# One group of 28 heads instead of groups of 16 and 12 in front of the expert tiles

**Trace summary.** One profiled execution on the slowest core, in us unless ns is written; L12 is line 12 of the kernel. 1 busy time (PEld: TensorE's weight loads), 2 busy tenths in 40 slices (PEclk: granted clock), 3 DMA queues, 4 the chain that ended last, 5 costly groups with the idle time before them and its releaser, 6 DMA issues.

```text
span 658.0 us, 11026 instructions
## 1 busy us (share of the span) xinstructions
PE 636.8 (97%) x3288; PEld 486.6 (74%) x3288; DVE 498.2 (76%) x1075; ACT 336.9 (51%) x877; POOL 206.4 (31%) x189
## 2 busy tenths in 40 slices
PE   7999998999899998999999999999999899999997
PEld 6888786877778776788778887887787676766443
DVE  4999997998999999998778887778884334700175
ACT  4665554553545553656566655545445574655110
POOL 2002184055128218401700034100600077400472
PEclk7999998999999999899999999999999899999999
DMA  8455758559456445544754447334643399995696
GB/s 235 164 150 161 222 207 265 173 184 300 131 149 215 104 127 185 160 141 134 224 178 155 141 160 246 123 120 146 204 148 113 128 314 394 364 305 182 210 301 218
DMA packets 72376, 127.96 MB, mean 194 GB/s; under 512 B 7616, under 2 KB 24128, under 8 KB 72320
## 3 DMA queue, kind: packets, MB, share of 16 engines
q1 hardware_dynamic: 63168, 97.56, 47.0%
q0 software_dynamic: 8960, 29.37, 12.6%
q10 hardware_dynamic: 192, 0.34, 0.2%
HBM read 79.72 MB, written 47.53 MB: 193 GB/s over the span
## 4 chain that ended last, share of the span: by engine, by line
PE 75%; DVE 13%; issue 5%; DMA 4%; ACT 1%; POOL 0%; DVEq 0%; SPq 0%; ACTq 0%; POOLq 0%
PE y L813 26%; PE h_ps L882 10%; PE o_ps L902 9%; PE xg_ps L863 5%; PE y L954 4%; PE y L927 4%; PE m_ps L837 3%; PE o_ps L813 3%; DVE weighted L1152 3%; DMA weighted<-in_x_turned_dram 2%; PE xg_ps L813 2%; PE t_ps L787 2%; PE h_ps L813 2%; PE t_ps L824 2%; DMA c_row<-in_c_flat_dram 2%
## 5 line engine op out<-in xcount | busy, mean ns | idle before, releaser
L813 PE MATMUL y<-pair,toep 128*128 128x256 f32 (+1 forms) x904 | 238.2, 405 | 0.0
L813 PEld LDWEIGHTS y<-pair,toep 128*128 128x128 f32 x904 | 164.3, 192 | 34.5 <-issue 0.4
L512 POOL TENSOR_TENSOR rstd<-ve,minus_half 128x2 f32<-128x2 f32 (+2 forms) x26 | 26.5, 1018 | 291.9 <-DVE ve L1064 291.8
L882 PEld LDWEIGHTS h_ps<-wa,xg_turned 128*128 128x128 f32 x560 | 71.6, 193 | 29.9 <-issue 28.2
L537 POOL DMA_INDIRECT sorted_rows<-xn,slot_of x56 | 79.7, 1423 | 26.4 <-issue 14.9
L882 PE MATMUL h_ps<-wa,xg_turned 128*128 x560 | 76.7, 280 | 0.4 <-ACT xg_turned L656 0.2
L656 ACT COPY xg_turned<-xg_ps 128x512 f32<-128x512 f32 x70 | 41.2, 588 | 64.8 <-PE xg_ps L863 64.3
L902 PE MATMUL o_ps<-wb,hidden_turned 128*128 x140 | 73.1, 604 | 0.0
L1135 DVE TENSOR_TENSOR weighted<-y,qs 128x320 f32<-128x320 f32 x78 | 38.3, 491 | 42.4 <-PE y L813 41.9
L1152 DVE TENSOR_TENSOR weighted<-weighted 128x768 f32<-128x768 f32 x64 | 61.2, 956 | 10.1 <-issue 7.6
L1147 DVE TENSOR_TENSOR weighted<-weighted 128x768 f32<-128x768 f32 x64 | 61.2, 957 | 1.5 <-ACT weighted L594 1.1
(11 more groups left out here) (151 smaller groups left out, 1050.2 us busy)
## 6 DMA issues: line engine op xcount, KB each, us to landing
xg<-sorted_rows SPq DMA_DIRECT2D x70, 256.0 KB, 3.7
outputs<-yo SPq DMA_DIRECT2D x70, 256.0 KB, 3.3
c_in<-in_c_t_dram SPq DMA_DIRECT2D x32, 352.0 KB, 5.0
x<-in_x_t_dram SPq DMA_DIRECT2D x32, 256.0 KB, 5.4
weighted<-in_x_turned_dram SPq DMA_DIRECT2D x32, 256.0 KB, 3.6
out_dram<-x SPq DMA_DIRECT2D x32, 256.0 KB, 3.9
toep<-padded_taps SPq DMA_DIRECT2D x31, 256.0 KB, 4.5
sorted_rows<-xg SPq DMA_DIRECT2D x23, 256.0 KB, 6.2
```

Source lines behind the costliest of these rows:

```text
L512: nc.gpsimd.tensor_tensor(out, base, minus_half[:, 0:n], ALU.pow).then_inc(done, 1)
L813: product = pe.matmul(unit_ps[bank_of(no)][:, 0:hi - lo], toep[:, h % 2, (r - n) * P:(r - n + 1) * P], pair[:, h % 2, n, lo:hi], start=(n ...
L882: product = pe.matmul(h_ps[:, 0:RANK], xgt[:, n * P:(n + 1) * P], wa_flat[:, bass.ds(offsets[t] + n * RANK, RANK)], start=(n == 0), stop=( ...
```

**Starting point.**

| what | value |
|---|---|
| median of 3 runs | 657.53 us |
| the profiled execution, its own time / its span | 659.95 / 658.0 us |
| busy share PE, VectorE (DVE), ScalarE (ACT), GpSimd (POOL) | 97%, 76%, 51%, 31% |
| 33 to 280 us (convolution without tiles): PE, DVE busy | 235.6, 238.0 of 247 us |
| 280 to 492 us (convolution with tiles): PE, DVE busy | 212.0, 173.7 of 212 us |
| 492 to 612 us (tiles and the steps through all experts): PE, DVE busy | 118.0, 41.2 of 120 us |
| 612 to 658 us: PE, DVE, POOL busy | 42.5, 23.1, 24.5 of 46 us |
| last VectorE operation on a convolution result starts | 510.6 us |
| last tile's output product starts | 610.3 us |

**Computes.**

```python
def conv_attention(k, v, q, ssm_kernel, D):       # k = v = context, q = layernorm(x)
    kv = einsum('bhil,bhjl->bijhl', k_, v_)
    y = irfft(rfft(kv, 1024) * rfft(ssm_kernel, 1024))[..., :512]   # causal convolution, one filter a head
    return einsum('bijhl,bhil->bjhl', y + kv * D, q_)

x = x + conv_attention(...)
h = layernorm(x)                                  # 4096 rows of 512
logits = h / norm(h) @ router_w                   # 8 experts
rw, chosen = top_k(softmax(logits), 2); rw = rw / rw.sum()
x = x + sum_e combine[:, e] * (h @ Wa[e] @ Wb[e]) # 512 -> 128 -> 512
```

**Change tried.**

```diff
-WINDOWS = [16, 12]
+WINDOWS = [28]
```

**Estimate beforehand.** TensorE sets the pace behind the convolution, then GpSimd's gathers: convolution to about 452, tiles 146 and steps 38 us to near 642, gathers from 646 to near 718, then 5, 1.6 and 4 us give 729 us, between 718 and 742.

**Effect.** Change in run time: +9.8%.

The changed kernel takes 720.47 us, median of 4 runs (719.08 to 726.08), beside 657.41 us for the kernel before in the same comparison. The ratio is 1.098, 95% interval 1.093 to 1.103. It is 63 us slower.

A forecast was written before the change was run, and what follows sets the result against it.

The forecast's parts named there:

- a slot without tiles leaves TensorE room: Convolution slots: 13.5 us without tiles, 18.6 with three, so a tile fills idle time and costs only about 1.7 us.
- the convolution ends 58 us earlier: End of the convolution: 11 x 5.1 + 2 = 58 us earlier, last VectorE operation at about 452 instead of 510.6.
- the forecast allowed 2: End of the convolution: the 2 us added to 11 x 5.1 in the 58 us by which it ends earlier.
- 61 tiles at 2.4 us and the small steps of 2.5 heads at 15.2 us follow: Behind the convolution, TensorE setting the pace: 146 us of tiles plus 38 us of steps; last tile ends near 642.
- 6 us in it by which the same sum fell short: Behind the convolution: the same sum for the kernel before falls 6 us short of its 611.
- 56 gathers at 1.25 to 1.33 us follow: Behind the last tile: GpSimd's gathers, two per head for 28 heads, take 70 to 74 us, from 646 to near 718.
- ten buffers suffice: Fetches behind the last tile: ten buffers are enough at this pace, VectorE needing 1.5 us of every 2.6.
- TensorE has some 23 us left behind the last tile: Behind the last tile: TensorE still has some 23 us of work, while all 28 heads wait to be fetched.
- The other side, an end at 652: Whole kernel: fetches keep pace with TensorE, idle 5% and 6 us slack vanish; held unlikely, faster by over 0.2% 1%.

**Why the prediction was right, and where it was 8.5 us too high.**

**The main cause.** The 63 us are two losses less one gain, and two further kernels give their sizes. First, the change moves all but 2 of 38 tiles out of the slots of the convolution (one slot for each head), where they cost little, to behind it: the kernel before with its tiles held back to slot 31 took 701.3 us instead of 657.4, 43.9 us more. Second, it leaves 28 instead of 12 heads to be fetched once the last tile is stored: with 16 of these heads fetched early (from rows that aren't the expert outputs, same count and size) the changed kernel took 682.1 us instead of 720.5, so the wait for 32 more gathers behind the last tile is 38.4 us. The gain lies between those two kernels, which both have 12 heads to fetch behind a last tile and differ in 70 or 63 tiles: 701.3 - 682.1 = 19.2 us, of which seven tiles at 2.35 us are 16; most of the rest lies ahead of the tiles, as the convolution ended at 441.6 and 445.5. That 43.9 + 38.4 - 19.2 gives the 63.1 is no check of its own, since the four times cancel; what was measured is each part.

The 43.9 us are themselves a net figure. In the changed kernel, and in the one with the tiles held back, heads 20 to 31 use a form in which TensorE turns (transposes) c and VectorE needs one operation instead of six for a head's own products. With the six put back, and nothing else, the changed kernel took 740.4 us instead of 720.5 (one run). So without this help the tiles' new place would have cost some 64 us, an estimate from these runs (43.9 + 19.9); no run has it alone.

**That a slot without tiles leaves TensorE room, so that a tile there is cheap.** Right. The forecast put a slot at 13.5 us without tiles and 18.6 us with three; after the change it was 13.4. Three tiles are 3 x 2.35 = 7.05 us of TensorE's time and lengthen a slot by 5.2 us. TensorE's idle share of 4% in a slot without tiles (0.5 us) and the four products that turn c, missing in a slot with tiles (0.275 us each, 1.1 us), account for most of the difference (an estimate). TensorE can drop these products because VectorE then has time for the six operations: in the kernel before TensorE (PE) was busy all of the 200 us from 280 to 480, and VectorE (DVE) 163.3 (the columns are PE, PEld, DVE, ACT, POOL, then clock, DMA share, GB/s):

```profile
280.00:480.00 200.00, 200.00 (x1110) 159.79 (x1109) 163.30 (x380) 111.27 (x299) 43.42 (x43) 1.00 0.53 166
```

In slots without tiles VectorE has no such time: there the six operations lengthened a slot by 1.6 us, while TensorE's busy share fell from 96% to 86%.

**That the convolution ends 58 us earlier.** This term was mis-sized; it is the miss. The last result came 67.6 us earlier, at 443.0 and not at 452. Up to the moment at which TensorE turns the last head's q the gain was 61.6 us where 56 were forecast. Of the 5.6 us 4.5 lie ahead of head 19, in slots that have no tiles in either kernel. There the forecast took the kernel before as it was, but 2.5 us of it belong to the group of 16: once it is complete, VectorE forms the table of its tiles (L1311 to L1350), and that fell into a slot of 15.85 us, from the first to the last of these lines before,

```profile
243.63 0.69 DVE L1071 TENSOR_TENSOR pair<-t_ps,c_in 128x512 f32<-128x512 f32 x1
...
256.48 0.45 DVE L1344 TENSOR_REDUCE of_k<-passed 1x39 f32<-1x312 f32 x1
...
259.48 0.67 DVE L1071 TENSOR_TENSOR pair<-t_ps,c_in 128x512 f32<-128x512 f32 x1
```

which took 13.33 us after:

```profile
241.69 0.68 DVE L1071 TENSOR_TENSOR pair<-t_ps,c_in 128x512 f32<-128x512 f32 x1
...
255.02 0.68 DVE L1071 TENSOR_TENSOR pair<-t_ps,c_in 128x512 f32<-128x512 f32 x1
```

The twelve slots from there on took 13.49 us each, with the table of the group of 28 among them, as the forecast had it. And from the last turn of q to the last result it took 25.0 us instead of 31.0 before, 6.0 us less where the forecast allowed 2: before, six tiles were begun in that stretch, after only three. Some of the 9 us can be spread between executions: three profiled executions with one group of 28 and the short form ended the convolution at 443.0, 441.6 and 440.2.

**That 61 tiles at 2.4 us and the small steps of 2.5 heads at 15.2 us follow.** Right: from the last convolution result to the last tile's product it took 188.7 us; the forecast had 190, with 6 us in it by which the same sum fell short for the kernel before. Beside the 99.7 us of before the difference is 89.0, and 29 more tiles at 2.4 and 14 more small steps at 15.2 / 11 = 1.4 us give 89.

**That 56 gathers at 1.25 to 1.33 us follow, begun 4 us behind the last tile, and about 11 us to the end.** Right: begun 4.2 us behind the product of the last tile, 73.6 us from first to last, 10.4 us to the end, together 88.2 us where the forecast had 87. That the pace is GpSimd's and not that of the bytes was open in the forecast; gathers of half a row kept the 73.6 us to the tenth. That ten buffers suffice was right too: before seven of the gathers a VectorE addition was the last thing to end, and still GpSimd's gap before them was 0.30 us, as before the others.

**That TensorE has some 23 us left behind the last tile.** Right: its last product started at 655.2, 23.5 us behind the last tile's. It stood idle for the last 64 us.

**The other side, an end at 652.** It needed the fetches to be hidden. With 16 of 28 heads fetched early the kernel still took 682.1 us, 24.7 above the kernel before: even with a tail as short as before, the tiles' new place costs more (43.9 us) than the larger group brings (19.2 us).

**What to carry to other kernels.**

A larger group saves padding (here seven tiles, 16 us), but it delays its first consumer and lengthens the drain behind its last producer; price all three by rows before choosing it. Work of an engine is worth moving into a stage that another engine limits: read each stage's own busy shares, since a tile that takes 2.35 us behind the convolution took about 1.8 us within it (with 36 tiles held back it ended 65.1 us earlier, part of which is VectorE's shorter form). Such a form goes with the stage: the six operations cost 1.6 us a slot where VectorE is full; where TensorE is, VectorE had room for them (163.3 of 200 us busy), though no run tested it. A mean over slots hides work that comes once in a group, as the 2.5 us of the table here. And count the instructions that can start only behind the last producer: here their number times GpSimd's time for one was a floor that half the bytes didn't lower.

**What the runs showed of the hardware.**

An indirect DMA of 128 rows occupies GpSimd for 0.95 us and the next starts 0.30 us later, with 2 KB rows and with 1 KB rows. Beside VectorE's additions it can take longer. In the changed kernel 15 of the 16 gathers that no addition overlaps took 0.94 to 0.96 us and the first one 1.04; of the 40 that one overlaps, half took 1.00 to 1.44 us and half 0.95. While VectorE's additions ran without a gap from 656.45 to 662.3 the gathers took 1.15 us, and 0.95 us in the gap behind them:

```profile
656.45 2.98 DVE L1378 SCALAR_TENSOR_TENSOR x<-pair,share,x 128x512 f32<-128x512 f32 x4
...
659.34 2.98 DVE L1378 SCALAR_TENSOR_TENSOR x<-qs,share,x 128x512 f32<-128x512 f32 x4
659.76 1.15 POOL L553 DMA_INDIRECT qs<-outputs,out_of  x1 [0.30 <-issue]
661.21 1.15 POOL L553 DMA_INDIRECT qs<-outputs,out_of  x1 [0.30 <-issue]
662.66 0.95 POOL L553 DMA_INDIRECT got<-outputs,out_of  x1 [0.31 <-DVE x L1378]
```

but later one took 0.95 us with additions running from its start to its end:

```profile
704.30 1.60 DVE L1378 SCALAR_TENSOR_TENSOR x<-pair,share,x 128x512 f32<-128x512 f32 x2 [1.50 <-DMA pair<-outputs,out_of]
...
704.38 0.95 POOL L553 DMA_INDIRECT pair<-outputs,out_of  x1 [0.30 <-issue]
```

Over the tail the distance of two gathers is 1.34 us on average instead of 1.25, some 5 us in all. The Trainium skill, page "SBUF — State Buffer", section "SBUF: two separate sides", says that GpSimd and VectorE share one pair of SBUF ports, that whichever operation starts first has it for its whole length, and that a VectorE operation with two SBUF inputs stands in the way only of a GpSimd operation that reads SBUF. The additions have two SBUF inputs, and a gather reads its row numbers from SBUF. The trace agrees in part: only gathers beside an addition were longer (apart from the first), but half of those beside one weren't. No run took the additions away, so the cause of the 5 us is not shown.
